# A vision tower on one core: scan tiles of (32 channels, 4 states) with repeated delta, and a convolution read from PSUM

## The chip, the cores and the metric

One core of a Trainium2 chip runs the whole program: TensorE (PE, with its weight loads PEld), VectorE (DVE), ScalarE (ACT), GpSimd (POOL), and SyncE (SP), which here issues nearly all DMAs. PE's clock is granted at one of two levels, 1.2 or 2.4 GHz; the profile gives it as a share of the higher one. The metric is the device time of one execution in microseconds (us), all in float32.

## The reference, cut to what matters

The input is 8 images of 512 tokens; H = 256. A first layer mixes four planes into hidden states; then a Mamba block, a mixture of experts, a relative attention and a modulated feed-forward follow. The change lies in the Mamba block alone (512 inner channels, 16 states):

```python
xz = x @ W_in;  x_in, z = split(xz)
u = silu(causal_conv4(x_in) + conv_b)              # 4 taps per channel
dt_lr, Bm, Cm = split(u @ W_xproj, [16, 16, 16])
delta = softplus(dt_lr @ W_dt + b_dt)              # one per token and channel
dA = exp(delta * A);  dBu = (delta * u) * Bm       # one per token, channel and state
h = dA * h + dBu                                   # along the 512 tokens
y = sum_over_states(h * Cm)
out = ((y + D_skip * u) * silu(z)) @ W_out
```

## The kernel before

The first part, `mamba_and_experts`, runs rounds r = -1 to 8, each of 32 steps k. In round r batch b = r is scanned, batch m = r - 1 has its routing and experts, and batch n = r + 1 its front (token mixing, norm, inner projection, convolution, step sizes). The order of every engine's work is written out by hand, step by step; semaphores join the engines, and each engine takes its instructions in that order.

**The scan.** A pair g = 32 b + k is a tile of 128 partitions x (2 x 512 tokens): 16 states x 8 channels on the partitions, two groups of channels in the free dimension. The 512 channels of a batch are four chunks c of 128, so a chunk has 8 pairs. delta and du = delta * u are stored to HBM (`store_chunk`, steps 26 to 29 of the round before), and `load_pair` on SP reads each pair back, 8 rows repeated for 16 states, into `du_rep` and `d_rep` (512 KB each, REP = 3 buffers), four steps ahead. The first of the two loads waits until POOL is done with the buffer, the second until ACT's last decay has read it. POOL (`inject`) multiplies `du_rep` by B, which lies repeated in `b_rep`, into `hs` (5 buffers); ACT (`decay`) makes exp(delta * A) in PSUM banks 0 and 1; DVE scans each half (`scan`, L816), and a step later multiplies both halves by C (`read`, L824), which `set_c` has put into PSUM bank 2 once for the batch. PE (`read_out`) sums over states into bank 3 after every second pair. At every eighth pair DVE applies `skip`.

**B and C** come from two groups of four matmuls (`states`) against weights whose columns are repeated eight times, at steps 24 and 25, and ACT copies each (`take_bc`).

**The front.** `x_part` (steps 10, 11, 13, 14) puts one chunk of the inner projection into PSUM bank 5; ACT (`take_x`) copies it to `xpad` and multiplies it by the last tap; DVE adds the other three taps from `xpad` for two chunks at a time (`conv`, L861, steps 13 to 18). z follows at steps 16, 18, 26 and 29, `low_rank` at 21, `step_size` with ACT's `take_dt` at 22 and 23, ACT's Exp and Ln (`soften`, `logarithm`) at 24, POOL's `discretise` at 25 to 28. All of these, the front's mean and the routing's `turn` share bank 5.

**The experts.** `expert_up` on PE (step k for j = k - 9), tanh on ACT, the product on DVE a step later, for routed ones POOL's `share`, then `expert_down`. SP loads weights (`wud`, 5 buffers) and the combination weights spread over partitions (`ring`). At the start of a round PE has the token matmuls (steps 0 to 3, after DVE's `expert_end` in step 0) and `project` (step 1), on which DVE's `residual` in step 2 waits.

## Time and profile before

| | us |
|---|---|
| median of 3 runs (2637.17 to 2646.39) | 2645.59 |
| the profiled execution, its own time | 2642.39 |
| its span, first to last instruction | 2640.6 |
| DVE busy in the span | 1769.5 |
| ACT busy | 803.6 |
| POOL busy | 897.1 |
| PE busy (matmuls as modelled) | 2156.2 |

The scan of batch 0 begins at 102.2 us, that of batch 1 at 273.6, the last one ends at 1746; the experts of the last batch, the attention and the last feed-forward follow. Busy time over the whole span is a mean over stages of different kinds, so the rows below are cut by stage. The round scanned from 917.2 to 1132.8 us is looked at step by step; its step 3 begins at 943.1, step 8 at 968.6, step 13 at 1006.5, step 21 at 1062.2 and step 27 at 1104.0.

### The profile page before, as it was taken

Reading aid. Unit: us, or ns where it says so; the run is one execution under the profiler, and the core shown is the slowest. Engines: PE = TensorE matmul, PEld = TensorE weight load, DVE = VectorE, ACT = ScalarE, POOL = GpSimd, SP = SyncE. Lnnn points to the kernel's source line nnn. Section 1 sums busy time; section 2 is a strip of 40 time slices with the busy share of each in tenths; the row PEclk is TensorE's granted clock in tenths of the full one; section 3 lists DMA queues with packets and bytes.
Section 4 is the critical chain, followed back from the end, with each engine's and each line's share of the span. In section 5 each row is a group of like instructions: output and inputs, shape, how many; then the busy total and the mean of one; then the engine's idle time right before and its main releaser. Section 6 shows DMA issues by size and latency. Waiting matters only on the chain. (4 is left out here: it accounts for less than half of the span.)

```text
span 2640.6 us, 18367 instructions
## 1 busy us (share of the span) xinstructions
PE 2156.2 (82%) x5632; PEld 888.4 (34%) x5636; DVE 1769.5 (67%) x1854; ACT 803.6 (30%) x1214; POOL 897.1 (34%) x479
## 2 busy tenths in 40 slices
PE   6556678878868878887887876779899999889999
PEld 2111333332333332332333222234344444333443
DVE  2288697698689679679779769753338999833000
ACT  2344334334333433433433333321330000301211
POOL 0355345535535534644553554623000000600000
PEclk8767779979979878988987886889999999999999
DMA  3597878878888796897788888933100000566321
GB/s 114 152 237 196 233 189 224 227 202 221 234 207 212 216 237 183 225 238 199 215 232 196 211 228 202 260 95 108 40 0 0 0 0 0 215 248 241 119 80 56
DMA packets 150840, 441.74 MB, mean 167 GB/s; under 512 B 18193, under 2 KB 29897, under 8 KB 146146
## 3 DMA queue, kind: packets, MB, share of 16 engines
q1 hardware_dynamic: 146434, 416.58, 58.7%
q10 hardware_dynamic: 2304, 16.78, 1.5%
q0 software_dynamic: 2016, 7.34, 0.7%
q8 instruction: 41, 0.67, 0.1%
q14 instruction: 45, 0.37, 0.1%
HBM read 399.48 MB, written 41.16 MB: 167 GB/s over the span
## 5 line engine op out<-in xcount | busy, mean ns | idle before, releaser
L366 POOL TENSOR_TENSOR hs<-du_rep,b_rep 128x1024 f32<-128x1024 f32 x256 | 609.9, 2385 | 691.5 <-DMA du_rep<-du_d 410.8
L816 DVE TENSOR_TENSOR_SCAN hs<-ps,hs 128x512 f32<-128x512 f32 x512 | 605.0, 1209 | 214.7 <-ACT ps L406 205.2
L406 ACT ACTIVATE ps<-d_rep,a_rep 128x512 f32<-128x512 f32 x512 | 347.4, 687 | 486.3 <-DVE hs L816 285.9
L575 PE MATMUL ps<-mx,wud 128*128 128x512 f32 x512 | 282.2, 679 | 104.6 <-DMA wud<-in_wud_dram 53.2
L575 PE MATMUL ps<-hs,sel 128*32 128x512 f32 x1024 | 176.0, 767 | 167.8 <-DVE hs L824 167.8
L824 DVE TENSOR_TENSOR hs<-hs,ps 128x1024 f32<-128x1024 f32 x256 | 308.3, 1204 | 0.0
L575 PE MATMUL ps<-m_act,wud 128*128 128x512 f32 x512 | 248.5, 611 | 0.5 <-POOL m_act L374 0.5
L374 POOL TENSOR_TENSOR m_act<-m_act,ring 128x512 f32<-128x512 f32 x128 | 166.2, 1298 | 211.0 <-DMA ring<-comb_d 110.6
L488 ACT ACTIVATE m_act<-ps 128x512 f32<-128x512 f32 x160 | 95.3, 596 | 356.2 <-PE ps L575 356.1
L852 DVE SCALAR_TENSOR_TENSOR m_act<-m_act,ps 128x512 f32<-128x512 f32 x160 | 107.1, 670 | 142.0 <-ACT m_act L488 141.8
L575 PEld LDWEIGHTS ps<-mx,wud 128*128 128x128 f32 x512 | 100.3, 208 | 255.4 <-issue 178.4
L575 PE MATMUL ps<-mx,sup_w 128*128 128x512 f32 x128 | 101.9, 945 | 80.6 <-DVE m_act L852 80.6
L1762 DVE SCALAR_TENSOR_TENSOR x_in<-ps,mb,hT 128x512 f32<-128x512 f32 x16 | 11.3, 746 | 210.2 <-PE ps L1562 210.2
L575 PEld LDWEIGHTS ps<-m_act,wud 128*128 128x128 f32 x512 | 95.3, 195 | 156.6 <-issue 151.4
L575 PE MATMUL ps<-xn,w_in 128*128 128x512 f32 x256 | 134.4, 651 | 9.4 <-DVE zg L837 3.8
L1536 POOL MEMSET base_f<- 128x128 f32 x1 | 0.2, 205 | 410.3 <-POOLq L1073 410.3
L1093 PE MATMUL ps<-prod,heads 128*128 128x512 f32 x256 | 121.6, 606 | 9.1 <-DVE prod L1318 8.2
L1093 PE MATMUL ps<-w_row,unheads 128*128 128x512 f32 x256 | 120.2, 595 | 3.7 <-DVE part L1345 3.6
L575 PEld LDWEIGHTS ps<-hs,sel 128*32 128x32 f32 x1024 | 22.5, 121 | 285.9 <-DVE hs L824 190.0
L861 DVE SCALAR_TENSOR_TENSOR u_raw<-xpad,taps,u_raw 128x512 f32<-128x512 f32 x96 | 110.7, 1192 | 9.2 <-ACT u_raw L451 9.1
L1555 POOL DMA_DIRECT2D out_dram<-x_in x8 | 5.7, 718 | 319.8 <-DVE x_in L1762 319.8
L1562 PE MATMUL ps<-xn_f,tw 128*128 128x512 f32 x256 | 111.3, 592 | 2.4 <-DVE mixed L1755 2.4
(191 smaller groups left out, 2856.5 us busy)
## 6 DMA issues: line engine op xcount, KB each, us to landing
du_rep<-du_d SPq DMA_DIRECT2D x256, 512.0 KB, 8.9
d_rep<-delta_d SPq DMA_DIRECT2D x256, 512.0 KB, 7.4
wud<-in_wud_dram SPq DMA_DIRECT2D x128, 256.0 KB, 6.6
ring<-comb_d SPq DMA_DIRECT2D x128, 256.0 KB, 5.5
tw<-in_tw_dram SPq DMA_DIRECT2D x16, 1024.0 KB, 12.3
own_w<-mixed ACTq DMA_DIRECT2D x16, 1024.0 KB, 8.7
tw<-own_w SPq DMA_DIRECT2D x16, 1024.0 KB, 7.8
x_in<-in_x_dram SPq DMA_DIRECT2D x16, 512.0 KB, 11.2
```

The source lines that it names most:

```text
L366: G.tensor_tensor(hs[:, g % HS, :].rearrange("p (e t) -> p e t", e=2), du_rep[:, g % REP, :].rearrange("p (e t) -> p e t", e=2), spread_ov ...
L374: G.tensor_tensor(m_act[:, j % MA, :], m_act[:, j % MA, :], ring[:, at % CR, :], ALU.mult).then_inc(comb_pool.sem, 1)
L406: A.activation(ps[:, e, :], d_rep[:, g % REP, e * S:(e + 1) * S], ACT.Exp, scale=a_rep[:, t:t + 1])\
L488: A.activation(m_act[:, j % MA, :], ps[:, up_bank(m, j), :], ACT.Tanh, scale=0.5).then_inc(up_scalar.sem, 1)
L575: return nc.tensor.matmul(o, w, x, start=first, stop=last)
L816: V.tensor_tensor_scan(h, ps[:, e, :], h, 0.0, ALU.mult, ALU.add).then_inc(scan_vector.sem, 1)
L824: V.tensor_tensor(h, h, spread_over(ps[:, 2, :], 2), ALU.mult).then_inc(read_vector.sem, 1)
L852: V.scalar_tensor_tensor(v, v, 1.0, ps[:, up_bank(m, j), :], ALU.add, ALU.mult).then_inc(act_vector.sem, 1)
L861: last = V.scalar_tensor_tensor(u_raw[:, c, :], xpad[:, c, tap:tap + S], taps[:, c, tap:tap + 1], u_raw[:, c, :], ALU.mult, ALU.add)
L1093: return nc.tensor.matmul(o, w, x, start=first, stop=last)
L1562: return nc.tensor.matmul(o, w, x, start=first, stop=last)
L1762: last = V.scalar_tensor_tensor(res[:, b % 2, c, :], ps[:, 4 + 2 * (b % 2) + c, :], mb[:, FC + c, b:b + 1], hT[:, c, tok_cols(b)], ALU.add ...
```

## The change

The scan's partitions now hold 32 channels x 4 states. One tile of delta (and one of du) holds half a chunk, 32 channels x 2, repeated four times, and serves the four state groups: `load_du` and `load_delta` are issued twice a chunk each. B and C are stored as 32 rows to a new HBM tensor `bc_d`, and `load_bc` reads, for every second pair, four rows of both back, spread over 32 channels, into `bc_rep` (512 KB, 3 buffers); `inject` reads B there, and `set_c` copies C to bank 2 for every second pair instead of once a batch. The projection of u gives the step sizes' 16 rows and B and C (64 columns) in one group of four matmuls; `states` and `take_bc` go, `take_lr` copies both parts, and SP stores B and C at step 22. `read_out` takes the same selection for all.

The convolution reads PSUM: `take_x` writes only the last tap's product, and DVE adds three taps from bank 5, one chunk a step (14 to 17), each in place from column j on; `xpad` is gone. `x_part` moves to steps 13 to 16, each waiting for the convolution of the chunk before it (the first one for `comb_t`), z0 and z1 to 18 and 19, `silu_u` and the gates with them.

```diff
-            def load_pair(g):
...
-                if k % 8 == 0:
-                    sp.wait_ge(delta_stored[k // 8], 32 * (b + 1))
-                if g >= REP:
-                    sp.wait_ge(input_pool.sem, input_pool.at(*name_k(g - REP)))
-                sp.dma_start(du_rep[:, g % REP, :], replicated(du_d, b, k)).then_inc(du_loaded[g % REP], 16)
-                if g >= REP:
-                    sp.wait_ge(decay_scalar.sem, decay_scalar.at(*last_tile(g - REP)))
-                sp.dma_start(d_rep[:, g % REP, :], replicated(delta_d, b, k)).then_inc(d_loaded[g % REP], 16)
+            def spread(src, b, c, jj):
+                rows = src[b % 2, c, :, 2 * jj:2 * jj + 2, :].rearrange("q (o j) t -> q o (j t)", o=1)
+                return rows.to_broadcast([32, 4, 2 * S])
+
+            def free_half(h):
+                b, at = divmod(h - REP, 2 * DC)
+                return b, at // 2 * 8 + 6 + at % 2
...
+            def load_delta(b, c, jj):
+                h = (b * DC + c) * 2 + jj
+                sp.wait_ge(delta_stored[c], 32 * (b + 1))
+                if h >= REP:
+                    fb, fk = free_half(h)
+                    sp.wait_ge(decay_scalar.sem, decay_scalar.at(fb, f"t{2 * fk + 1}"))
+                sp.dma_start(d_rep[:, h % REP, :], spread(delta_d, b, c, jj)).then_inc(d_loaded[h % REP], 16)
+
+            def load_bc(g):
+                b, at = divmod(g, PAIRS // 2)
+                if at == 0:
+                    sp.wait_ge(bc_stored, 16 * (b + 1))
                 if g >= REP:
...
+                    fb, fat = divmod(g - REP, PAIRS // 2)
+                    sp.wait_ge(input_pool.sem, input_pool.at(fb, f"k{2 * fat + 1}"))
+                    sp.wait_ge(c_scalar.sem, c_scalar.at(fb, f"c{fat}"))
+                rows = bc_d[b % 2, 4 * (at % 4):4 * (at % 4) + 4, :].rearrange("(o n) t -> o n t", o=1)
+                sp.dma_start(bc_rep[:, g % REP, :], rows.to_broadcast([32, 4, 2 * S])).then_inc(bc_loaded[g % REP], 16)
...
+            def load_scan(at):
+
+                b, k = divmod(at + 4, PAIRS)
+                if batch(b) is not None:
+                    if k % 8 == 0:
+                        load_du(b, k // 8, 0)
+                        load_delta(b, k // 8, 0)
+                    if k % 8 == 1:
+                        load_du(b, k // 8, 1)
+                    if k % 8 == 2:
+                        load_delta(b, k // 8, 1)
+                    if k % 2 == 0:
+                        load_bc(b * (PAIRS // 2) + k // 2)
...
+                if n is not None and k == 22:
+                    sp.wait_ge(dt_scalar.sem, dt_scalar.at(n, "bc"))
+                    sp.dma_start(bc_d[n % 2].rearrange("n (x t) -> (n x) t", x=2), bc_t).then_inc(bc_stored, 16)
...
+            def set_c(b, at):
+                g = b * (PAIRS // 2) + at
+                if g:
+                    pb, pk = pair_of(2 * g - 1)
+                    act.wait_ge(read_vector.sem, read_vector.at(pb, f"k{pk}"))
+                act.wait_ge(bc_loaded[g % REP], 16 * (g // REP + 1))
+                A.activation(ps[:, 2, :], bc_rep[:, g % REP, S:], ACT.Copy).then_inc(c_scalar.sem, 1)
...
-                A.activation(xpad[:, c, TAPS - 1:], ps[:, 5, :], ACT.Copy).then_inc(x_scalar.sem, 1)
-                act.wait_ge(x_scalar.sem, x_scalar.at(n, f"x{c}"))
-                A.activation(u_raw[:, c, :], xpad[:, c, TAPS - 1:], ACT.Identity,
+                A.activation(u_raw[:, c, :], ps[:, 5, :], ACT.Identity,
...
+                if n:
+                    act.wait_ge(bc_stored, 16 * n)
+                A.activation(bc_t, ps[32:64, 5, :], ACT.Copy).then_inc(dt_scalar.sem, 1)
...
             def x_part(m, n, c):
-                if c == 0:
+                if c:
+                    pe.wait_ge(conv_vector.sem, conv_vector.at(n, f"x{c - 1}{TAPS - 1}"))
+                else:
                     pe.wait_ge(front_vector.sem, front_vector.at(n, "xn"))
                     if m is not None:
-                        pe.wait_ge(route_scalar.sem, route_scalar.at(m, "e"))
-                elif c == 2 and m is not None:
-                    pe.wait_ge(route_scalar.sem, route_scalar.at(m, "comb_t"))
-                else:
-                    pe.wait_ge(x_scalar.sem, x_scalar.at(n, f"x{c - 1}"))
+                        pe.wait_ge(route_scalar.sem, route_scalar.at(m, "comb_t"))
...
-                    last = mm(ps[0:NS, 5, :], w_x[:, c, 2 * P:], u[:, n % 2, c, :], c == 0, c == DC - 1)
+                    last = mm(ps[0:64, 5, :], w_x[:, c, :], u[:, n % 2, c, :], c == 0, c == DC - 1)
...
+            def conv(n, c):
+                dve.wait_ge(x_scalar.sem, x_scalar.at(n, f"tap{c}"))
+                for j in range(1, TAPS):
+                    if j > 1:
+                        dve.wait_ge(conv_vector.sem, conv_vector.at(n, f"x{c}{j - 1}"))
+                    V.scalar_tensor_tensor(u_raw[:, c, j:], ps[:, 5, 0:S - j], taps[:, c, TAPS - 1 - j:TAPS - j],
+                                           u_raw[:, c, j:], ALU.mult, ALU.add).then_inc(conv_vector.sem, 1)
```

## Rows read from the trace of the kernel before

**Rows 1.** Busy us (instructions) per engine by stage, then clock, DMA share, GB/s.

```profile
102.20:273.60 171.40, 85.36 (x228) 26.38 (x228) 130.72 (x122) 69.54 (x101) 85.61 (x40) 0.68 0.86 221
273.60:1561.80 1288.20, 1045.30 (x2880) 416.94 (x2880) 1024.50 (x1085) 493.17 (x744) 636.78 (x336) 0.86 0.82 216
1561.80:1746.00 184.20, 126.58 (x356) 48.07 (x356) 147.68 (x162) 57.73 (x91) 93.43 (x47) 0.81 0.91 227
```

**Rows 2.** Waits, whole program: who waited for whom, us, times, longest us.

```profile
POOL hs L366 <- DMA du_rep<-du_d: 410.8, 133, 7.3
ACT ps L406 <- DMA d_rep<-delta_d: 199.6, 48, 8.8
```

**Rows 3.** Waits of DVE in the round from 917.2 to 1132.8 us.

```profile
DVE hs L816 <- ACT ps L406: 27.1, 11, 5.8
DVE inv L950 <- ACT inv L443: 2.2, 1, 2.2
```

**Rows 4.** Busy us as in rows 1 (PE, PEld, DVE, ACT, POOL), same round.

```profile
917.20:943.10 25.90, 22.66 (x60) 9.35 (x61) 14.04 (x15) 4.61 (x8) 7.04 (x3) 0.93 0.90 228
943.10:968.60 25.50, 19.24 (x77) 11.86 (x76) 20.60 (x20) 13.00 (x19) 11.76 (x5) 0.73 1.00 245
1006.50:1062.20 55.70, 47.13 (x131) 16.87 (x131) 52.73 (x51) 22.00 (x34) 29.13 (x16) 0.91 0.77 205
1062.20:1104.00 41.80, 39.58 (x96) 14.10 (x94) 26.89 (x27) 22.28 (x32) 25.61 (x16) 0.96 0.88 232
1104.00:1132.80 28.80, 21.67 (x62) 7.51 (x60) 19.51 (x19) 9.11 (x15) 18.24 (x12) 0.88 0.71 214
```

**Rows 5.** Timeline, steps 0 to 2: start us, us, what [idle before <-releaser].

```profile
929.29 7.03 PE L575 MATMUL ps<-u,w_out 128*128 128x512 f32 x16
933.91 1.30 ACT L406 ACTIVATE ps<-d_rep,a_rep 128x512 f32<-128x512 f32 x2 [8.84 <-DMA d_rep<-delta_d]
936.95 1.22 DVE L841 SCALAR_TENSOR_TENSOR hT<-ps,hT 128x1024 f32<-128x1024 f32 x1
```

**Rows 6.** Timeline of PE, steps 25 to 29.

```profile
1099.13 3.60 PE L575 MATMUL ps<-u,w_x 128*128 128x512 f32 x8
1117.88 3.75 PE L575 MATMUL ps<-mx,wud 128*128 128x512 f32 x4 [5.37 <-DMA wud<-in_wud_dram]
```

**Rows 7.** The copy of C by line: duration ns min/median/max.

```profile
L413 ACT ACTIVATE ps<-c_rep x8: 579/580/582, 110.5 to 1567.6; 128x512 f32<-128x512 f32 x8
```

**Rows 8.** The tile of delta, issue to landing; the page's DMA issues.

```profile
DMA to landing us min/median/max: 4.4/7.4/19.7
ring<-comb_d SPq DMA_DIRECT2D x128, 256.0 KB, 5.5
```

**Rows 9.** Taps, ACT's first tap (ns min/median/max), the page's expert product (mean ns).

```profile
L861 DVE SCALAR_TENSOR_TENSOR u_raw<-xpad,taps,u_raw x96: 736/747/2842, 44.1 to 1475.5; 128x512 f32<-128x512 f32 x96
L451 ACT ACTIVATE u_raw<-xpad,tap_b,taps x32: 812/814/818, 40.6 to 1451.4; 128x512 f32<-128x512 f32 x32
L852 DVE SCALAR_TENSOR_TENSOR m_act<-m_act,ps 128x512 f32<-128x512 f32 x160 | 107.1, 670 | 142.0 <-ACT m_act L488 141.8
```

**Rows 10.** Timeline, steps 13 and 14.

```profile
1009.82 5.11 POOL L366 TENSOR_TENSOR hs<-du_rep,b_rep 128x1024 f32<-128x1024 f32 x2 [12.88 <-PE ps L575]
1010.52 4.96 DVE L861 SCALAR_TENSOR_TENSOR u_raw<-xpad,taps,u_raw 128x512 f32<-128x512 f32 x2
1016.06 1.88 PE L575 MATMUL ps<-xn,w_in 128*128 128x512 f32 x4
```

**Rows 11.** Timeline of the prologue, before any scan.

```profile
43.27 1.98 PE L575 MATMUL ps<-xn,w_in 128*128 128x512 f32 x4 [0.69 <-ACT xpad L449]
59.22 5.30 PE L575 MATMUL ps<-u,w_x 128*16 128x512 f32 x8 [2.89 <-DVE u L869]
```

**Rows 12.** DMA, 1640 to 1742 us: packets; the queue's share of 16 engines.

```profile
DMA packets 9035, 24.85 MB, mean 244 GB/s; under 512 B 1016, under 2 KB 1016, under 8 KB 9031
q1 hardware_dynamic: 9031, 24.80, 97.4%
```

More of the change, by code:

```diff
@@ L169, in mamba_and_experts @@
     du_loaded = [sem(f"du_loaded{i}") for i in range(REP)]
+    bc_loaded = [sem(f"bc_loaded{i}") for i in range(REP)]
     wud_loaded = [sem(f"wud_loaded{i}") for i in range(WR)]
@@ L172, in mamba_and_experts @@
     delta_stored = [sem(f"delta_stored{c}") for c in range(DC)]
+    bc_stored = sem("bc_stored")
     comb_stored = sem("comb_stored")
-    setup_vector = Steps(sem("setup_vector"), [f"tok{k}" for k in range(XC)] + ["tap", "tapb", "cap", "aneg", "ones", "pad"])
+    setup_vector = Steps(sem("setup_vector"), [f"tok{k}" for k in range(XC)] + ["tap", "tapb", "cap", "aneg", "ones"])
     setup_scalar = Steps(sem("setup_scalar"), ["aexp"])
@@ L190, in mamba_and_experts @@
     route_scalar = Steps(sem("route_scalar"), ["sq", "std", "e", "comb_t"])
[L191 removed]
+    x_scalar = Steps(sem("x_scalar"), [f"tap{c}" for c in range(DC)])
     z_scalar = Steps(sem("z_scalar"), ["th0", "th1", "th2", "raw", "th3"])
     u_scalar = Steps(sem("u_scalar"), ["th0", "th1"])
[L194 to L196 removed]
+    dt_scalar = Steps(sem("dt_scalar"), ["lr", "bc"] + [n for c in range(DC) for n in (f"abs{c}", f"pos{c}")] + ["exp", "ln"])
+    c_scalar = Steps(sem("c_scalar"), [f"c{i}" for i in range(PAIRS // 2)])
     decay_scalar = Steps(sem("decay_scalar"), [f"t{t}" for t in range(2 * PAIRS)])
@@ L200, in mamba_and_experts @@
     front_vector = Steps(sem("front_vector"), ["xc", "inv", "xn"])
-    conv_vector = Steps(sem("conv_vector"), [f"{h}{j}" for h in range(2) for j in range(1, TAPS)])
+    conv_vector = Steps(sem("conv_vector"), [f"x{c}{j}" for c in range(DC) for j in range(1, TAPS)])
     u_vector = Steps(sem("u_vector"), ["u0", "u1"])
@@ L476, in logarithm @@
                 A.activation(delta[:], delta[:], ACT.Ln, bias=1.0).then_inc(dt_scalar.sem, 1)
-            def take_bc(n, name, dst):
-                act.wait_ge(bc_tensor.sem, bc_tensor.at(n, name))
-                A.activation(dst, ps[:, 5, :], ACT.Copy).then_inc(bc_scalar.sem, 1)
             def expert(m, j):
@@ L551, in after @@
                         logarithm(n)
-                    if k == 25:
-                        take_bc(n, "b", b_rep[:, n % 2, :])
                     if k == 26:
@@ L852, in expert @@
                 V.scalar_tensor_tensor(v, v, 1.0, ps[:, up_bank(m, j), :], ALU.add, ALU.mult).then_inc(act_vector.sem, 1)
-            def conv(n, h, j):
-                tap = TAPS - 1 - j
-                if j > 1:
-                    dve.wait_ge(conv_vector.sem, conv_vector.at(n, f"{h}{j - 1}"))
-                else:
-                    dve.wait_ge(x_scalar.sem, x_scalar.at(n, f"tap{2 * h + 1}"))
-                for c in (2 * h, 2 * h + 1):
-                    last = V.scalar_tensor_tensor(u_raw[:, c, :], xpad[:, c, tap:tap + S], taps[:, c, tap:tap + 1],
-                                                  u_raw[:, c, :], ALU.mult, ALU.add)
-                last.then_inc(conv_vector.sem, 1)
+            def conv(n, c):
[5 more added lines that the diff above has]
+                                           u_raw[:, c, j:], ALU.mult, ALU.add).then_inc(conv_vector.sem, 1)
             def silu_u(n, h):
```

147 lines of the change are left out of this document (56 added, 91 removed).

## The prediction

> **What bounds the kernel now.** I read the busy time by stage first [rows 1]. Batch 0 is scanned alone (171.4 us), then come six rounds of 1288.2 / 6 = 214.7 us in which batch r is scanned, batch r - 1 has its experts and batch r + 1 its front, then batch 7 with the experts of batch 6 (184.2 us). DVE is busy 130.7, 1024.5 / 6 = 170.8 and 147.7 us of these, so it stands idle 41, 44 and 36 us in them, while the DMA share is 0.82 to 0.91 [rows 1]. The waits over the whole program name the DMA twice: POOL waits 410.8 us for `du_rep`, ACT 199.6 us for `d_rep` [rows 2]. POOL runs ahead of DVE, so its waits cost little; DVE waits mostly for the decay that ACT makes (27.1 of 44.7 us in the round that I take as the pattern) [rows 3]. Where in a round that is, the windows tell [rows 4]: steps 0 to 2 (25.9 us, DVE busy 14.0), 3 to 7 (25.5, 20.6), 13 to 20 (55.7, 52.7), 21 to 26 (41.8, 26.9), 27 to 31 (28.8, 19.5). Only the third of these is DVE's. In steps 21 to 26 PE is busy 39.6 of 41.8 us, so that stretch is PE's and its round trips with ACT.
>
> **Part 1: fewer bytes for the scan.** Before, a batch reads 32 pairs x 2 x 512 KB; after, 8 halves x 2 x 512 KB and 16 groups of B and C x 512 KB: 64 transfers become 32. A round moves 216 GB/s x 214.7 us = 46 MB [rows 1]; 32 x 0.52 MB less are some 30 MB, and over 199 us that is 150 GB/s.
> What DVE gets of it depends on what is late next. I follow the one round.
> Steps 0 to 2: ACT waits 8.84 us for `d_rep` [rows 5]. But DVE's residual in step 2 needs `project`, which PE starts after the token matmuls, at 929.29, and ends at 936.3 [rows 5]; that run begins when DVE has done `expert_end` in step 0, and the change moves none of it. Without any DMA wait step 2 still can't end before 936.3 + 1.2 (residual) + 1.2 (scan) = 938.8; step 3 began at 943.1. Gain 4.3 us of 11.9 idle. Bounds: 0 (PE a little later) and 11.9.
> Steps 3 to 7: DVE's 20.6 us and the 2.2 us for which it waits for the square root's `inv` [rows 3], against 25.5: gain 2.7, from 0 to 4.9.
> Steps 27 to 31: PE waits 5.37 us for `wud` [rows 6], whose issue stood on SP behind a `d_rep` wait and whose transfer met the stores of delta. SP no longer waits for a decay every step, so it issues earlier and lands sooner. By hand, with the expert chain (two matmul groups of 1.7 us on PE a step, tanh 0.6) and POOL's four discretisations as the next limits, the five steps take 22.4 us: gain 6.4.
> Steps 8 to 12: POOL's injections come sooner and lock fewer of the router's operations: gain 1, from 0 to 2.
> **Part 2: B and C as rows.** The two `states` groups leave PE, 3.6 us each [rows 6], with ACT's two copies behind them. They stand in steps 24 and 25, where ACT has Exp, two table loads and Ln to do anyway. Added there: a copy of B and C beside `take_lr` (0.6), on which `step_size` waits, and one of the new copies of C (0.58 [rows 7]) ahead of Exp. So +1 in steps 22 to 25, and -2 in step 26, which no longer waits for `b_rep`: gain 1.
> The 15 more copies of C a batch are 8.7 us of ACT. Each waits for DVE's `read` and must be done before the next even `read`; DVE has a scan of 1.2 us between that and the next use of ACT's decay, so I cost them at nothing. ACT's queue behind it holds the expert's tanh, which waits for PE until later. Without that cover each costs up to 0.58 us, 9 us a round.
> SP: loads of a second half wait for the injection or the decay of the third half back, and wud, ring and B/C stand behind that in SP's queue. The half of delta is asked for after step 8c - 3 and needed by the decay for step 8c + 1, with three steps of about 4 us, so 11 us, between; landing took 4.4 to 19.7 us, median 7.4, in today's crowded queue [rows 8]. The B/C load has no row; its 4 KB rows are read by 32 partitions. The nearest are `ring`, one row for all partitions, 5.5 us for 256 KB, and `d_rep` itself. I take 7 and nothing exposed.
> **Part 3: convolution from PSUM.** Before, 96 taps take 110.7 us, median 747 ns but up to 2842 [rows 9]: a pair took 4.96 us while POOL's two injections held on from 1009.82 to 1014.9 [rows 10]. After, each reads bank 5 as the expert's product does, at 670 ns [rows 9]: I take 0.70 each, bounds 0.67 and 0.75, so 5.4 us less of DVE a round. The Trainium skill ("Perfetto Trace Analysis", section Optimizing Scalar/DVE Operations) puts DVE's access overhead at about 60 ns in SBUF and 125 ns in PSUM, so each tap would be dearer than an undisturbed one of today by an estimated 65 ns; no row of this trace shows PSUM dearer. By that page the sum below would come out about 13 us longer.
> But bank 5 is now held through the taps: `x_part` c waits for conv c - 1, tap c for `x_part` c, conv c for the tap. A link is PE 1.9 (after the expert's 1.7), ACT 0.8 [rows 9] (0.6 if it takes what the other copies take), DVE 2.1: 6.5 us, and a DVE step with its conv is 6.2. And the first `x_part` now waits for `comb_t`, so it starts where the third one stands today, at 1016.06 [rows 10]. Followed through these links and the experts' work between them, conv 3 ends some 6 us sooner than now, but z0, its gate, z1 and its gate then stand behind it instead of beside it, and `low_rank` starts when it does now. Gain in steps 13 to 20: 0, from -4 (PE at half clock) to +5.
> **Part 4: the prologue.** With nothing beside it the same chain is bare: four links of 5 us where now PE's 1.98 and a copy make 2.7 [rows 11], then z0 and z1 with their gates, 8 us, ahead of `low_rank`. It starts at 59.22 now [rows 11]; counted from the first group's end it would at 65.8. With 0.6 for the copy and 2 for B/C as third transfer ahead of the first injection: 9 us lost, from 4 to 14.
>
> **The sum.** A full round: 4.3 + 2.7 + 1 + 0 + 1 + 6.4 = 15.4 us, from 6 to 25; six of them 92 (36 to 150). Batch 0: DVE 130.7 - 5 for the taps + 17 of idle time that isn't the DMA's (14.9 as in steps 21 to 26, 2.2 for tables) = 143 against 171.4: 28 (20 to 36). Batch 7: the last 102 us run at 244 GB/s with 97.4% of the DMA engines [rows 12], so 250 GB/s is the ceiling; a step there needs 1.05 MB instead of 1.57, 4.2 us beside DVE's 4.1 and PE's 4.0, so 84 instead of 102; steps 0 to 2 have no tokens to wait for and give 7: together 25 (12 to 32). Sum 92 + 28 + 25 - 9 = 136. The profiled execution took 2642.4 us (span 2640.6, 1.8 around it), 3 below the median of the three runs: 2642.4 - 136 = **2506 us**. Attention and the last feed-forward are not touched.
>
> **The rivals.**
> *DVE alone sets the pace.* If the bank 5 chain hides and PE's tokens and projection run earlier, a round keeps only the idle time of steps 21 to 26: 24 us gained a round, 144 + 33 + 30 - 6 = 201, so 2441. For it: DVE is the busiest engine of the middle steps. Against: PE is busy 22.7 of 25.9 us in steps 0 to 2 [rows 4].
> *PE keeps what the DMA gives up.* The link is longer than I think, or PE falls to the lower clock more often; 4 us gained a round: 24 + 28 + 20 - 9 = 63, so 2579. For it: steps 13 to 26 have PE at 86.7 of 97.5 us [rows 4].
> *The half of delta is late.* It decides once landing takes more than the 11 us of cover. At the 16 us seen at the start of a round a boundary costs 5 us, 4 x 8 of them 160: 2506 + 160 = 2666, slower than before. For it: the 19.7 us [rows 8], and that all other loads queue behind this wait. Against: those came with 1 MB of x and a full queue, of which a third is gone.
> *B and C spread slowly*, so that the traffic doesn't fall as its bytes say: `ring` shows no such price; this goes with the second rival.
>
> **How the numbers follow.** Forecast 0.54 (2460 to 2550), DVE alone 0.20, PE keeps it 0.16, a far end of that within half a per cent 0.04, late halves 0.06. A measurement of this kernel can tell about 0.5%, 13 us, from no change. Faster 0.90, same 0.04, slower 0.06. The range takes in both faster rivals and the far ends of the rounds' bounds less their joint extremes: 2430 to 2580.
>
> **What would show it.** Right: POOL's wait for `du_rep` and ACT's for `d_rep` nearly gone, DMA share in the rounds near 0.55, rounds of 199 us, batch 0 near 143, batch 7 near 159, first scan near 111 us, taps at 0.7 us; in steps 0 to 2 DVE waiting for `project`. Wrong: DVE still waiting for decays whose ACT waits for `d_rep` at k = 1 of a chunk (late halves), DVE waiting for taps, or PE for conv, for several us a step (the link), or no idle time outside steps 21 to 26 (DVE alone).

## The result and the profile after

The changed kernel takes 2576.86 us (median of 4 runs, 2573.15 to 2580.46) against 2645.99 for the kernel before in the same comparison: a ratio of 0.9744, interval 0.9717 to 0.9771. It is faster, as forecast, but the gain is 69 us where 140 were forecast (2506); the time lies near the upper end of the stated range (2430 to 2580). In the profiled executions the spans are 2578.7 and 2640.6, 61.9 us apart. The stages (first scan, batch 0, the six full rounds, batch 7, what follows the last scan), from the starts of the scans in the trace:

| kernel | first scan | batch 0 | six rounds | batch 7 | rest | span |
|---|---|---|---|---|---|---|
| before | 102.2 | 171.4 | 1288.2 | 184.2 | 894.6 | 2640.6 |
| after | 121.0 | 158.8 | 1235.6 | 162.5 | 900.8 | 2578.7 |
| gain | -18.8 | 12.6 | 52.6 | 21.7 | -6.2 | 61.9 |
| forecast | -9 | 28 | 92 | 25 | 0 | 136 |

The busy time by stage of the kernel after, as in [rows 1]: the rounds move 145 GB/s, as forecast (150), but the DMA share has fallen from 0.82 to 0.43, further than the forecast 0.55, and the granted clock of PE from 0.86 to 0.84.

```profile
121.00:279.80 158.80, 75.26 (x212) 22.95 (x212) 130.38 (x122) 75.06 (x110) 85.12 (x40) 0.65 0.39 133
279.80:1515.40 1235.60, 1024.80 (x2784) 410.73 (x2784) 994.11 (x1085) 529.86 (x804) 631.99 (x338) 0.84 0.43 145
1515.40:1677.90 162.50, 120.67 (x356) 47.28 (x356) 150.29 (x162) 67.59 (x106) 91.80 (x47) 0.82 0.43 145
```

The waits over the whole program, as in [rows 2]. POOL's 410.8 us for `du_rep` are 8.7 now, ACT's 199.6 for `d_rep` 57.4; POOL waits longer for PE instead (373.5 us, 280.3 before), and DVE still waits 120.1 us for decays (205.2 before) and 104.8 for the expert's tanh (141.8 before):

```profile
POOL hs L392 <- PE ps L597: 373.5, 53, 12.2
...
DVE hs L822 <- ACT ps L433: 120.1, 57, 8.9
...
DVE m_act L858 <- ACT m_act L514: 104.8, 48, 3.6
...
ACT ps L433 <- DMA d_rep<-delta_d: 57.4, 9, 12.8
...
POOL hs L392 <- DMA du_rep<-du_d: 8.7, 4, 4.1
```

One full round in the windows of [rows 4] (steps 0 to 2, 3 to 7, 8 to 12, 13 to 20, 21 to 26, 27 to 31):

```profile
901.00:922.50 21.50, 19.07 (x51) 7.63 (x52) 15.86 (x15) 5.73 (x9) 9.35 (x5) 0.92 0.65 232
922.50:946.80 24.30, 20.76 (x82) 12.37 (x81) 21.24 (x21) 13.84 (x20) 12.92 (x6) 0.76 0.40 141
946.80:981.70 34.90, 23.49 (x57) 10.63 (x57) 34.09 (x53) 10.46 (x17) 9.33 (x4) 0.65 0.18 61
981.70:1039.90 58.20, 49.74 (x138) 18.22 (x137) 48.42 (x52) 24.34 (x38) 27.45 (x15) 0.90 0.44 147
1039.90:1082.10 42.20, 35.69 (x83) 12.53 (x80) 26.84 (x27) 23.45 (x34) 23.83 (x14) 0.88 0.43 127
1082.10:1105.80 23.70, 21.61 (x62) 7.10 (x61) 19.40 (x20) 10.51 (x17) 22.50 (x15) 0.93 0.60 219
```

Against the round of before the six stretches gain 4.4, 1.2, 3.0, -2.5, -0.4 and 5.1 us, 10.8 in all (forecast 4.3, 2.7, 1, 0, 1, 6.4: 15.4). In steps 13 to 20 DVE has 4.3 us less to do than before and takes 2.5 longer.

The taps went as costed, 0.75 instead of 0.70 us, and the copies of C are as dear as before; no engine is shown waiting for the latter. Duration in ns, min/median/max, by line (the first line answers to the first of [rows 9], the second to [rows 7]):

```profile
L865 DVE SCALAR_TENSOR_TENSOR u_raw<-ps,taps,u_raw x96: 737/748/751, 43.2 to 1426.3; 128x511 f32<-128x511 f32 x32, 128x510 f32<-128x510 f32 x32, 128x509 f32<-128x509 f32 x32
...
L442 ACT ACTIVATE ps<-bc_rep x128: 573/601/602, 132.1 to 1673.5; 128x512 f32<-128x512 f32 x128
```

### The profile page after: what moved, and what is told of

The parts are those of the page before. It is cut to its first block and busy times, and to the rows that moved or that the text cites. A ratio compares the mean times of both kernels' runs of the same rounds, so it can differ in the third digit from the quotient of the medians.

```text
span 2578.7 us, 18408 instructions
## 1 busy us (share of the span) xinstructions
PE 2125.0 (82%) x5508; PEld 881.2 (34%) x5508; DVE 1739.8 (67%) x1853; ACT 853.6 (33%) x1294; POOL 888.7 (34%) x479
## 5 line engine op out<-in xcount | busy, mean ns | idle before, releaser
L392 POOL TENSOR_TENSOR hs<-du_rep,bc_rep 128x1024 f32<-128x1024 f32 x256 | 604.5, 2371 | 584.3 <-PE ps L597 373.5
L822 DVE TENSOR_TENSOR_SCAN hs<-ps,hs 128x512 f32<-128x512 f32 x512 | 602.4, 1208 | 142.8 <-ACT ps L433 120.1
L858 DVE SCALAR_TENSOR_TENSOR m_act<-m_act,ps 128x512 f32<-128x512 f32 x160 | 107.4, 672 | 105.3 <-ACT m_act L514 104.8
L597 PE MATMUL ps<-mx,sup_w 128*128 128x512 f32 x128 | 111.6, 1026 | 70.5 <-DVE m_act L858 70.5
L597 PE MATMUL ps<-xn,w_in 128*128 128x512 f32 x256 | 143.4, 688 | 28.5 <-DVE u_raw L865 19.1
L1762 DVE SCALAR_TENSOR_TENSOR x_in<-ps,mb,hT 128x512 f32<-128x512 f32 x16 | 11.3, 746 | 211.9 <-PE ps L1562 211.9
L1562 PE MATMUL ps<-tw 128*128 128x512 f32 x256 | 111.2, 592 | 0.0
## 6 DMA issues: line engine op xcount, KB each, us to landing
tw<-in_tw_dram SPq DMA_DIRECT2D x16, 1024.0 KB, 12.6
```

What stands on the lines that cost most here:

```text
L392: G.tensor_tensor(hs[:, g % HS, :].rearrange("p (e t) -> p e t", e=2), du_rep[:, h % REP, :].rearrange("p (e t) -> p e t", e=2), spread_ov ...
L597: return nc.tensor.matmul(o, w, x, start=first, stop=last)
L822: V.tensor_tensor_scan(h, ps[:, e, :], h, 0.0, ALU.mult, ALU.add).then_inc(scan_vector.sem, 1)
L858: V.scalar_tensor_tensor(v, v, 1.0, ps[:, up_bank(m, j), :], ALU.add, ALU.mult).then_inc(act_vector.sem, 1)
L1562: return nc.tensor.matmul(o, w, x, start=first, stop=last)
```

## The experiments

The question was what took the DMA's place: the chain through bank 5, PE's work, PE's granted clock, or transfers still. Stages of every kernel that was run, in us (a single time in the last column is a kernel that ran once):

| kernel | first scan | batch 0 | six rounds | batch 7 | rest | ratio to before (interval), or one time |
|---|---|---|---|---|---|---|
| e1_scan_only | 109.9 | 161.8 | 1223.3 | 162.9 | 900.2 | 0.9653 (0.9603 to 0.9703) |
| e2_conv_only | 117.7 | 172.3 | 1288.9 | 187.0 | 895.9 | 1.0058 (1.0031 to 1.0086) |
| e3_banks | 101.9 | 158.7 | 1232.4 | 162.7 | 898.7 | 2556.2 us |
| e4_filled | 115.0 | 159.0 | 1232.4 | 162.6 | 894.2 | 2565.0 us |
| e5_spare | 119.5 | 163.8 | 1267.0 | 167.8 | 896.6 | 0.9856 (0.9813 to 0.9898) |
| e6_ahead | 119.8 | 154.7 | 1233.3 | 162.2 | 898.8 | 2570.6 us |
| e7_late_gate | 116.4 | 158.8 | 1232.5 | 163.0 | 897.9 | 2570.4 us |
| e8_light | 116.9 | 161.3 | 1183.7 | 161.0 | 894.6 | 2519.3 us |
| e9_start | 104.3 | 154.1 | 1222.8 | 160.1 | 898.0 | 0.9590 (0.9552 to 0.9628) |
| e10_project_first | 104.2 | 154.3 | 1220.0 | 158.1 | 899.7 | 0.9532 (0.9492 to 0.9571) |
| e11_filled_round | 119.2 | 158.6 | 1210.0 | 162.5 | 898.1 | 0.9630 (0.9591 to 0.9668) |
| e12_all_filled | 105.4 | 150.7 | 1175.3 | 156.2 | 894.0 | 0.9366 (0.9338 to 0.9394) |
| e13_psum_filled | 103.6 | 151.1 | 1168.8 | 158.4 | 899.4 | 0.9344 (0.9324 to 0.9363) |

### One half of the change at a time

In e1 the new scan keeps the old convolution, in e2 the old scan gets the new one. The core of e1 against the changed kernel (e2 is the reverse, on the kernel before):

```diff
-                A.activation(u_raw[:, c, :], ps[:, 5, :], ACT.Identity,
+                A.activation(xpad[:, c, TAPS - 1:], ps[:, 5, :], ACT.Copy).then_inc(x_scalar.sem, 1)
+                act.wait_ge(x_scalar.sem, x_scalar.at(n, f"x{c}"))
+                A.activation(u_raw[:, c, :], xpad[:, c, TAPS - 1:], ACT.Identity,
...
-                if 13 <= k <= 16:
-                    x_part(m, n, k - 13)
-                if k in (18, 19, 26, 29):
-                    z_part(n, (18, 19, 26, 29).index(k))
+                if k in (10, 11, 13, 14):
+                    x_part(m, n, (10, 11, 13, 14).index(k))
+                if k in (16, 18, 26, 29):
+                    z_part(n, (16, 18, 26, 29).index(k))
```

> The new scan layout (repeated delta, B and C read back) with the convolution, the order of x and z and the buffers of the kernel before. Theory, that the convolution from PSUM took back part of the gain: the prologue's links are again 2.7 us, so the first scan begins near 104 us (102.2 before, about 2 more for the transfer of B and C) and not at 121.0; batch 0 takes 159 as in the changed kernel; a round loses no time to taps and gates in steps 14 to 19 and takes about 200 instead of 204.8; batch 7 takes 162.5, the rest 897. Sum 104 + 159 + 6 x 200.5 + 162.5 + 897 + 2 = 2527 us. Rival, that PE sets the rounds whichever way the convolution is made: rounds of 204.8 as in the changed kernel, only the prologue comes back: 2576.9 - 17 = 2560 us.

> The scan layout of the kernel before, with the convolution from PSUM and its order of x and z. Theory, that the chain through bank 5 costs what the changed kernel lost: first scan near 118.5 us instead of 102.2, and each of the six rounds 3 us longer than 214.7, the rest as before: 2646 + 16 + 18 = 2680 us. Rival, that in the rounds the transfers hide the chain and the shorter taps (0.77 us against 1.15 on average) even help: 2646 + 16 - 6 x 2 = 2650 us.

Measured: the whole gain is the scan's. e1 beats the changed kernel, and e2 is slower than before by 0.6%: 15.5 us in its prologue, as its theory said, and nothing either way in its rounds (1288.9 against 1288.2), where theory and rival each expected a difference. In e1's rounds the theory falls and the rival nearly holds: 203.9 us each, 2 less than the changed kernel's 205.9, not 5. One round of e1:

```profile
885.10:1088.80 203.70, 167.65 (x464) 65.55 (x464) 173.31 (x182) 90.52 (x138) 107.55 (x57) 0.87 0.43 147
```

DVE is busy 7.4 us longer there than in the round of after (173.3 against 165.9) and the round is no longer. So a saving of DVE's work alone doesn't shorten a round. Whether the chain through bank 5 costs nothing, or costs just what the shorter taps save, these two runs can't tell.

e2 also tells where one of PE's waits comes from. Over the six rounds its steps 17, 18 and 19 take 10.4, 4.0 and 11.1 us on average, with the scan and the transfers of before; the changed kernel's take 10.4, 4.0 and 11.7, those of the kernel before 9.6, 6.5 and 6.3. PE stands idle in the same place (e2):

```profile
1062.60 3.47 PE L572 MATMUL ps<-mx,wud 128*128 128x512 f32 x4 [6.53 <-DVE m_act L846]
```

### The prologue

The changed kernel's chain, in its timeline (start us, us, what, idle before and its releaser); before, [rows 11], a group took 1.98 us and 0.69 of idle time stood ahead of it:

```profile
45.55 3.78 PE L597 MATMUL ps<-xn,w_in 128*128 128x512 f32 x4 [3.22 <-DVE u_raw L865]
...
49.37 0.78 ACT L478 ACTIVATE u_raw<-ps,tap_b,taps 128x512 f32<-128x512 f32 x1 [6.22 <-PE ps L597]
...
50.18 2.32 DVE L865 SCALAR_TENSOR_TENSOR u_raw<-ps,taps,u_raw 128x511 f32<-128x511 f32 x3 [4.69 <-ACT u_raw L478]
...
52.55 3.78 PE L597 MATMUL ps<-xn,w_in 128*128 128x512 f32 x4 [3.22 <-DVE u_raw L865]
```

A link is 7.0 us: ACT 0.78 and DVE 2.32 as costed, but PE 3.78. The granted clock is 0.50 from 38.57 to 66.42. e3 takes the wait away by giving batch 0 other banks; e4 keeps it and keeps PE busy:

```diff
+    def x_bank(n, c):
+        return 5 if n else c
...
-                if c:
+                if c and n:
                     pe.wait_ge(conv_vector.sem, conv_vector.at(n, f"x{c - 1}{TAPS - 1}"))
```

```diff
+            def idle(count):
+                for i in range(count):
+                    mm(ps[:, 0, :], w_in[:, 0, 0:P], xn[:, 0, :], True, True)
...
                 inner(n, c).then_inc(x_tensor.sem, 1)
+                if n == 0:
+                    idle(3)
```

> The changed kernel, with x of batch 0 in PSUM banks 0 to 3 and its second z in bank 4, which nothing else uses then, so that PE runs the six groups without waiting for the convolution; later batches as they are. Theory, that the wait through bank 5 makes the prologue long, itself and by dropping PE to the lower clock: the groups follow each other at 1.98 us, the convolution of the four chunks is DVE's 4 x 2.4 us, low_rank starts near 58 us instead of 76.9, the first scan near 102 instead of 121.0. Rival, that PE runs at the lower clock there whatever it waits for: six groups of 3.7 us, low_rank near 65, first scan near 109.

> The changed kernel with three more matmuls of 512 columns into the unused bank 0 behind each of the first batch's x groups and its first two z groups, so that PE isn't idle while ACT and DVE work; nothing else is changed and their results aren't used. Theory, that PE's lower clock there comes from its idle gaps of 3.2 us: the granted clock stays at 1.0, a group takes 1.98 instead of 3.78 us, a link 5.2 instead of 7.0 us, low_rank starts near 67 us instead of 76.9, the first scan near 111. Rival, that the clock has another cause: groups stay at 3.78 us, the added matmuls take 1.7 us each, a link becomes 9 us, low_rank starts near 88 us.

Measured, e3: the six groups run in one piece, `low_rank` starts at 56.71 and the first scan at 101.9, as the theory has it.

```profile
39.07 12.21 PE L603 MATMUL ps<-xn,w_in 128*128 128x512 f32 x24 [1.40 <-DVE xn L966]
56.71 5.00 PE L603 MATMUL ps<-u,w_x 128*64 128x512 f32 x8 [5.43 <-DVE zg L849]
```

e4: x with its three added matmuls takes 4.56 us, a link 5.2, and the granted clock of the stretch (third number from the end of the second fence) is 0.95:

```profile
45.81 4.56 PE L597 MATMUL ps<-xn,w_in 128*128 128x512 f32 x10 [0.65 <-DVE u_raw L873]
51.02 4.56 PE L597 MATMUL ps<-xn,w_in 128*128 128x512 f32 x10 [0.65 <-DVE u_raw L873]
```

```profile
39.12:70.21 31.09, 28.50 (x60) 11.60 (x60) 12.63 (x16) 7.70 (x9) 0.00 (x0) 0.95 0.00 1
```

From the first x group to `low_rank` the changed kernel needs 38.3 us, e4 31.1, e3 17.6, the kernel before 23.1. So the wait through the bank costs up to 21 us there, 7 of them by the clock alone. The first scan comes later than forecast in e4 (115.0, not 111) mostly because `low_rank` does (70.2, not 67); from there to the first scan e4 takes 44.8 us, the changed kernel 44.1. In the six kernels that share the changed prologue the first scan lies between 116.4 and 121.0, so up to 4.6 of the 18.8 us lost is scatter.

### Is any of it still the DMA's?

```diff
+            def load_spare(g):
+                b, k = pair_of(g)
...
+                sp.dma_start(spare_d[g % 2].rearrange("(q o) t -> q o t", o=4), spread(du_d, b, k // 8, k % 2)).then_inc(spare_loaded[g % 2], 16)
...
                 if batch(b) is not None:
+                    load_spare(b * PAIRS + k)
```

```diff
+                if b == 0 and k < 4:
+                    if k == 0:
+                        load_du(0, 0, 0)
+                        load_delta(0, 0, 0)
+                        load_bc(0)
+                        load_du(0, 0, 1)
+                        load_delta(0, 0, 1)
+                        load_bc(1)
```

> The changed kernel with one more transfer of 512 KB in each step, from du's rows to an unused buffer in HBM, so that the scan's traffic is again what it was before the change (64 transfers of 512 KB a batch); nothing reads it. Theory, that the transfers no longer set any step: they land later (du_rep 5.8 us, d_rep 6.6 us now), but rounds stay at 204.8 us, the whole within 0.5% of the changed kernel (2565 to 2590 us). Rival, that the gain of the change is that of its smaller traffic: rounds go back towards 214.7, the whole to 2630 us.

> The changed kernel with the second half of delta and du and the second group of B and C of batch 0 asked for right behind the first, ahead of the stores of chunks 2 and 3 on SP. Theory, that batch 0's first step (11.2 us, 8.9 of it waiting for d_rep) waits for these stores: the step takes about 5 us, batch 0 152 to 153 us instead of 158.8, the rest stays. Rival, that the transfers are late for their own length or that the stores then delay the next chunk: step 0 gets under 2 us shorter, or later steps lose it again; batch 0 157 or more.

Measured, e5: neither. The traffic is that of before (441.82 MB against 441.74) and rounds take 211.2 us, 5.2 more. But it is all at one place: step 0 takes 11.8 instead of 6.3 us, step 2 10.2 instead of 9.5, the other thirty are within 0.1 us of what they were or shorter. At the start of a round the stores of delta and du, 2 MB of x and the first halves meet, and ACT stands still for `d_rep` (waits from 918.8 to 946, the start of a round):

```profile
ACT ps L443 <- DMA d_rep<-delta_d: 9.9, 1, 9.9
...
DVE hs L832 <- ACT ps L443: 6.9, 1, 6.9
```

So with the old traffic the transfers bind there, and only there, and 5.2 of the 8.8 us that a round had gained are lost again. e6: step 0 of batch 0 falls from 11.2 to 2.3 us, but step 3 rises from 5.1 to 9.6, since POOL now waits for the next group of B and C (its three loads at the start of batch 0 land after 11.7 to 15.0 us):

```profile
117.42 9.24 POOL L400 TENSOR_TENSOR hs<-du_rep,bc_rep 128x1024 f32<-128x1024 f32 x4 [9.83 <-DMA bc_rep<-bc_d]
136.04 6.96 POOL L400 TENSOR_TENSOR hs<-du_rep,bc_rep 128x1024 f32<-128x1024 f32 x3 [9.38 <-DMA bc_rep<-bc_d]
```

Batch 0 gains 4.1 us, less than the theory's 6 and more than the rival's 2: the loads mostly change places.

### What PE sets in a round

```diff
-                    if k == 26:
+                    if k == 27:
                         gate_z(n, 2)
```

```diff
+                parts = 1 if j >= SC and m < B - 1 else HC
-                for c in range(HC):
+                for c in range(parts):
...
-                for o in range(HC):
+                for o in range(HC) if j < SC or j == MOE - 1 or m == B - 1 else (j % 2,):
```

> The changed kernel with ACT's tanh of the third z moved one step later in its order (behind the second decay of the step in which DVE uses it). Theory, that what keeps step 27 long is ACT, which stands waiting for PE's z (4.3 us) with the next decay behind it: step 27 takes 6 us or less instead of 8.4, rounds 202 to 203 instead of 204.8, the whole 2560 to 2566 us. Rival, that PE's queue itself (z, two expert groups and the read-out at the lower clock) sets step 27 whoever waits: rounds 204 to 205.

> The changed kernel with half of the matmuls of the routed experts left out in all batches but the last (their first projection sums one of two halves, their second one writes one of two), which takes 16 x 1.7 = 27 us off PE in each round. Theory, that PE and its round trips set the rounds from step 13 on: DVE's waits there (29 us a round for tanh, decay and gates that stand behind PE) fall by 1 to 1.5 us a step, a round takes 188 to 195 us instead of 204.8, the whole 2480 to 2520 us. Rival, that a less busy PE is granted the lower clock more often and gives it back: rounds over 200 us, a mean granted clock in the rounds below that of the changed kernel.

Measured, e7: the rival. Step 27 takes 5.2 instead of 8.5 us, step 28 7.8 instead of 4.6; rounds stay at 204.8. Who waits for PE's queue doesn't matter, it has to be worked off. e8: a round takes 197.3 us on average, 8.6 less for some 24 us of PE's work (146.7 busy against 170.4), and PE is granted less:

```profile
869.30:1067.60 198.30, 146.71 (x404) 55.20 (x402) 165.56 (x182) 88.17 (x134) 105.00 (x56) 0.83 0.44 149
```

Both expectations hold in part: the round is shorter than the rival said and longer than the theory said, and the mean clock is 0.83 instead of 0.84 (0.82 instead of 0.84 over the six rounds). That only a third of the work taken off became time, at a lower clock, is what led to the last runs. (e8 computes less than the model asks for; it serves for its time alone.)

### The start of a round, and a better start of batch 0

e9 takes e1 and mends the prologue (banks as in e3, the order of e6, x of batch 1 earlier); e10 adds a new order in steps 1 and 2:

```diff
-                    if k == 30:
+                    if k == (4 if n == 0 else 30):
```

```diff
-                if n is not None and k < 4:
-                    tokens(n, k)
                 if m is not None and k == 1:
                     project(m)
+                if n is not None and k < 4:
+                    tokens(n, k)
...
+                if k == 1 and m is not None:
+                    skip(m, 3)
                 if b is not None:
                     scan(b, k, 0)
```

> The new scan layout with the old convolution (as in e1_scan_only), and for batch 0 alone: x in PSUM banks 0 to 3 and the second z in bank 4, so that PE runs the six groups back to back; the second half of delta and du and the second group of B and C asked for ahead of the stores of chunks 2 and 3; and the second half of batch 1's input asked for at step 4 of the prologue instead of step 30, out of the way of these loads. Theory, that the start is long by waits for one bank and by transfers that bunch up there: first scan near 101 us instead of 109.9, batch 0 near 152 us instead of 161.8, rounds of 203 us as in e1_scan_only, the whole near 2540 us. Rival, that the loads only change places with the stores, as the 4 us gained in e6_ahead suggest: batch 0 158 us or more, the whole near 2550 us.

> As e9_start, and at the start of a round DVE does the last chunk's skip and gate ahead of step 1's first scan, and PE the projection ahead of the second group of token matmuls. Theory, that step 2 is long because PE takes tokens first while DVE's residual waits (3.9 us in e1_scan_only): step 2 takes 5 to 6 us instead of 8.7, the next steps stay, a round takes about 200 us, the whole 20 us less than e9_start. Rival, that PE's whole work up to the last token matmul (some 26 us without a gap) sets steps 0 to 5 in either order: what step 2 gains, steps 3 to 5 lose while ACT waits for the tokens; rounds within 1.5 us of e9_start's.

Measured, e9: 2543.4 us, near the theory's 2540; first scan 104.3, batch 0 154.1. e10: DVE waits 3.7 instead of 5.6 us for the projection, but ACT 6.2 instead of 1.6 for the tokens behind it (waits of e10, 868.7 to 903, and of e9, 870.2 to 904.7):

```profile
ACT hT L479 <- PE ps L614: 6.2, 1, 6.2
...
DVE hT L867 <- PE ps L614: 3.7, 1, 3.7
```

```profile
DVE hT L867 <- PE ps L614: 5.6, 1, 5.6
...
ACT hT L479 <- PE ps L614: 1.6, 1, 1.6
```

Steps 0 to 5 take 34.9 us after 35.6 and the six rounds 1220.0 after 1222.8: the rival. What steps 1 and 2 gain, step 4 loses (8.7 us instead of 4.5). The intervals of the two ratios overlap, but all four runs of e10 (2524.7 to 2538.1 us) lie below all four of e9 (2539.5 to 2547.6). The profiled run of e10 is the slowest of its four, so where the others gained isn't in a trace.

### The granted clock in the rounds

Steps 17 to 19 of the changed kernel, PE, DVE's product and the gate of z0. PE stood idle for 6.54 us, until DVE had done a long step 17; the next expert group takes 3.78 us, and the read-out, another group and z stand behind it:

```profile
1020.77 0.66 DVE L858 SCALAR_TENSOR_TENSOR m_act<-m_act,ps 128x512 f32<-128x512 f32 x1
...
1021.49 3.78 PE L597 MATMUL ps<-mx,wud 128*128 128x512 f32 x4 [6.54 <-DVE m_act L858]
...
1025.20 1.94 PE L597 MATMUL ps<-hs,sel 128*32 128x512 f32 x8
...
1029.04 1.88 PE L597 MATMUL ps<-xn,w_in 128*128 128x512 f32 x4
...
1031.59 0.69 DVE L843 SCALAR_TENSOR_TENSOR zg<-zg,ps 128x512 f32<-128x512 f32 x1 [3.83 <-ACT zg L454]
```

Behind step 25 lies the second such place. PE waits 4.05 us there, again for DVE's product:

```profile
1079.97 3.78 PE L597 MATMUL ps<-mx,wud 128*128 128x512 f32 x4 [4.05 <-DVE m_act L858]
```

Before, the second group of `states` stood in it, at 1099.13 for 3.60 us [rows 6], and the next expert group took 1.88. Steps 26 and 27 take 4.0 and 8.5 us now and took 6.2 and 6.3 before; so they do in e2, which keeps that group.

e11 fills both gaps with matmuls whose results are overwritten; e12 does so at six places of e10:

```diff
+            def fill(count):
+                for i in range(count):
+                    mm(ps[:, 5, :], ident[:], w_in[:, 0, 0:S], True, True)
...
+                if r >= 0 and k == 17:
+                    pe.wait_ge(conv_vector.sem, conv_vector.at(n, f"x{DC - 1}{TAPS - 1}"))
+                    fill(4)
+                if r >= 0 and k == 25:
+                    pe.wait_ge(dt_scalar.sem, dt_scalar.at(n, "pos3"))
+                    fill(4)
```

> The changed kernel with four more matmuls of 512 columns into bank 5 at the end of PE's steps 17 and 25, while the bank is free and PE waits for DVE's product (6.5 and 4.0 us idle in these two places); their results are overwritten. Theory, that PE's lower clock after these gaps makes steps 19 and 27 long (the next expert group takes 3.78 instead of 1.98 us, and the read-out, another expert group and z stand behind it): the granted clock stays at 1.0 in both places, step 19 takes 9 to 10 us instead of 11.7, step 27 about 6.6 instead of 8.5, a round 200 to 201 us instead of 204.8, the whole 2545 to 2552 us. Rival, that PE's queue in those steps is long at either clock, or that the added matmuls hold up the expert's group behind them: rounds of 204 to 206 us.

> As e10_project_first, with such matmuls (two or four of 512 columns into bank 5, overwritten later) at the end of PE's steps 5, 9, 11, 15, 17 and 25 of every round, where PE waits 2.5 to 4.9 us for DVE and the granted clock is 0.5 behind it. Theory, that the clock is what these gaps cost: 1.7 us less in each of steps 10, 13, 19 and 27 at the least, rounds of 195 to 198 us instead of 203.4, the whole 2485 to 2500 us. Rival, that DVE is busy through most of these steps and hides PE's slower groups: rounds of 201 us or more, the whole 2515 us or more.

Measured, e11: the theory, with step 19 at 10.2 and step 27 at 5.8 us on average. The added matmuls and then the group at full speed:

```profile
1002.58 5.40 PE L597 MATMUL ps<-w_in,ident 128*128 128x512 f32 x8 [2.58 <-DVE u_raw L875]
...
1007.81 1.88 PE L597 MATMUL ps<-mx,wud 128*128 128x512 f32 x4
```

Steps 18 and 19, then step 27, of the changed kernel and of e11 (the granted clock is the third number from the end):

```profile
1019.70:1035.30 15.60, 13.81 (x31) 5.25 (x32) 10.65 (x11) 5.89 (x9) 7.16 (x4) 0.75 0.26 80
1082.10:1090.50 8.40, 8.40 (x22) 2.62 (x22) 4.15 (x5) 2.36 (x4) 7.36 (x6) 0.80 0.52 185
```

```profile
1004.70:1018.90 14.20, 14.20 (x38) 5.69 (x36) 10.89 (x12) 5.89 (x9) 7.16 (x4) 0.94 0.32 93
1064.00:1069.80 5.80, 5.80 (x20) 2.39 (x13) 4.04 (x6) 2.25 (x4) 5.72 (x5) 1.00 0.35 126
```

The six rounds take 1210.0 us instead of 1235.6 (e3, e4, e6 and e7, in which nothing shortens the full rounds, took 1232.4 to 1233.3, so the gain is 22 to 26 us), with no wait of the program taken away and more work on PE. A round's mean gain is 1.5 us in step 19, 2.7 in step 27 and 1.7 in step 23, which has no added matmuls near it but runs at 1.00 instead of 0.83 all the same; why isn't shown. Step 0 gives 1.9 us back. e12: 2482.4 us, a little better than the theory's 2485. Its rounds take 195.9 us, 7.5 less than e10's 203.3, although `fill` ahead of step 13 makes that step 1.7 us longer. Of the steps that the theory named, 19 and 27 gain 2.0 us each and step 10 nothing; steps 2, 7, 11, 17 and 23, which it didn't name, gain 1.1 to 2.1. One round of e10 and one of e12:

```profile
868.70:1072.30 203.60, 168.10 (x464) 65.91 (x464) 170.57 (x182) 90.44 (x138) 107.39 (x57) 0.87 0.43 146
```

```profile
841.60:1036.00 194.40, 173.88 (x508) 69.56 (x508) 166.68 (x182) 90.50 (x138) 106.85 (x56) 0.95 0.45 152
```

### The convolution from PSUM with the clock held

e13 is e12 with the changed kernel's convolution and order, batch 0's x in free banks, and the added matmuls of steps 9 to 11 and 17 where that order leaves bank 5 free:

```diff
+                if k in (9, 10, 11) and m is not None:
+                    pe.wait_ge(route_scalar.sem, route_scalar.at(m, "e"))
+                    fill({9: 4, 10: 2, 11: 2}[k])
+                if k == 17:
+                    pe.wait_ge(conv_vector.sem, conv_vector.at(n, f"x{DC - 1}{TAPS - 1}"))
+                    fill(4)
```

> As e12_all_filled, but with the convolution from PSUM of the changed kernel (its order of x, z and taps; x of batch 0 in free banks as in e3_banks), and added matmuls at the end of PE's steps 5, 9, 10, 11, 17 and 25. Theory, that the taps' saving (some 5 us of DVE a round) was only hidden by PE's lower clock: rounds of 190 to 194 us instead of 195.9, the whole 2450 to 2472 us. Rival, that the wait from chunk to chunk through bank 5 and the round trips between PE, ACT and DVE take it whatever the clock: rounds of 195 to 198 us, the whole 2478 us or more.

Measured: 2478.7 us, rounds of 194.8 on average, 1.1 less than e12's, although DVE is busy 4.7 us less in one (162.0 against 166.7): between the two, nearer the rival, and the intervals of e12 and e13 overlap. The two don't differ in the convolution alone: e13's order leaves no free bank for added matmuls in step 15, and its step 17 takes 10.4 us where e12's takes 9.0. What DVE waits for in one round of e13 shows where the chain through bank 5 stands at a granted clock of 0.94 too, 2.8 us for z0's gate (0.3 in e12) and 1.8 for a tap:

```profile
DVE m_act L890 <- ACT m_act L528: 5.0, 3, 2.6
DVE zg L875 <- ACT zg L468: 2.8, 1, 2.8
...
DVE u_raw L897 <- ACT u_raw L492: 1.8, 1, 1.8
```

## Why the prediction was right in direction and wrong in size

**The DMA wait.** Right in the main. POOL's wait went, and landing took 3.9 to 12.6 us for delta, median 6.6, and 5.6 for B and C where 7 was assumed. The third rival, the late half, comes true at the first chunk of a batch only: in step 0 of every round ACT waits for the second half of delta, 3.2 to 4.4 us in rounds 2 to 7, 9.8 in round 1 and 12.8 in batch 0, and at none of the other 24 boundaries.

**The full rounds** are where most of the gain went: 39.4 of the 74 us short. The step that failed is the one in which I followed PE's links in steps 13 to 20 and 27 to 31 and gave each group the 1.7 to 1.9 us that it takes at the full clock, with half clock only as a bound of -4; in steps 21 to 26 I costed the `states` groups that leave PE, and not the gap that they leave. DVE runs short steps and long ones (3.96 us in step 18, 10.4 in step 17), PE stands idle behind the long ones, and the groups behind that run at the lower clock: steps 13 to 20 lost 2.5 us instead of 0, steps 21 to 26 lost 0.4 instead of gaining 1, steps 27 to 31 gained 5.1 instead of 6.4. (Steps 3 to 7 fell 1.5 us short too and steps 8 to 12 gave 2.0 more than forecast; neither was followed.) The missing bytes are not what opens these gaps. In e5, with the bytes of before, steps 18 and 19 still take 4.0 and 11.3 us and steps 26 and 27 still 4.0 and 8.4; the first gap comes with the new order of the convolution (e2 has it), the second stands where `states` stood. e11 gives 22 to 26 of the 39.4 us back with nothing but PE kept busy at two places. That is the second rival, "PE keeps what the DMA gives up", with both its mechanisms named and 2579 as its time; I gave it 0.16. What spoke for it was in [rows 4] already: the clock was 0.73 in steps 3 to 7 and 0.88 in steps 27 to 31.

One thing stays open. The kernel before has such a place too, and it was never run with added matmuls:

```profile
1045.80 3.78 PE L575 MATMUL ps<-mx,wud 128*128 128x512 f32 x4 [4.45 <-DVE m_act L852]
```

In steps 23 and 27 the lower clock is the change's (0.83 and 0.80 in the round of after, 1.00 in both before), and there e11 gives back 4.3 us a round. The 1.5 us of step 19 might have been had before the change as well.

The Trainium skill ("TensorE: Matmul & The Clock Gate", section HAM oscillation — how this bites in real kernels) describes a kernel in which every wait for a DMA between groups of matmuls let PE fall back, so that each next group began at the lower clock. The trace agrees, with a wait for DVE: 6.54 us idle, then 3.78 us for a group of 1.88. The Trainium skill mends it there by regrouping the work; e11 and e12 show that matmuls for nothing in the gap do it here.

Of the 39.4 us, 27.6 are six times the 4.6 us by which the round that I followed fell short (10.8 for 15.4). The others come from applying one round to all: it was 0.9 us longer than the mean before (5.4 in six), and the first full round after took 211.4 us, 6.6 more than the others. Most of that is its step 0 (11.1 us instead of 5.3): ACT waits 9.8 us there for the second half of delta, and DVE 7.6 for the decay.

**Steps 0 to 2** were right in size and cause, 4.4 us for 4.3: the residual waits for the projection (DVE, 4.7 us in the round of after). In the traces of e9 and e10 the order of projection and tokens only moves the wait from one step to another.

**The convolution.** The taps were sized right (0.75 us, the upper bound, 4.9 us less of DVE a round), but they bought next to nothing: e1, e2 and, with PE kept busy, e13 differ from their partners by 2 us a round at most, in either direction. That the chain through bank 5 takes back what the taps save is what the forecast's 0 for steps 13 to 20 said; the runs agree with it, but don't measure the two parts separately. The estimate from the Trainium skill ("Perfetto Trace Analysis", section Optimizing Scalar/DVE Operations) that a tap from PSUM is dearer by 65 ns is not what the runs show: 748 ns against 739 for the undisturbed taps in batch 0 before. (The 13 us that the prediction made of it come out as 11, from 96 taps of 747 + 65 - 700 ns.)

**The prologue.** The chain was named rightly and mis-sized: four links of 7.0 us, not 5.0, for the same reason as in the rounds (PE 3.78 instead of 1.98). 18.8 us instead of 9, of which up to 4.6 is scatter.

**Batch 0** gained 12.6 us, not 28. DVE is busy 130.4 us there, not 125.7: only one of that batch's taps was stretched before (2326 ns), so its 12 taps fell by 1.0 us (10.0 to 9.0) and not by 5, and other operations took that back. And 8.9 us of waiting for the second half of delta in step 0 were not in the sum: I had put B and C behind the first loads, but not the second half behind the stores of chunks 2 and 3 on SP. Asking for it earlier gave back 4.1 us (e6).

**Batch 7** (21.7 for 25) was right. **The rest** lost 6.2 us in code that is not touched; over the fifteen profiles it lies between 894.0 and 900.8 whatever the kernel, so this is scatter.

## What to carry to other kernels

When a wait is removed from a kernel whose engines take turns, cost the engine that is next at the speed that it will have then, not at the speed that it shows now: here the new order of the convolution and the matmuls taken off PE opened gaps in its work, and keeping PE busy in two of them gave back 22 to 26 of the 39 us that the full rounds fell short. Read the granted clock stretch by stretch before the sum, and where a group of matmuls follows a long wait, cost it at the lower clock; if there is a free bank, matmuls for nothing in the gap are a cheap experiment (here 48.5 us of e10's 2530.9, between the medians of two comparisons). A chain through one shared PSUM bank, less what the shorter taps save, cost a full round 2 us at most, and 15 us where nothing ran beside it.

## What the runs showed of the hardware

A filled gap can be worth more than the work that fills it. In e12 PE is busy 5.8 us longer in a round than in e10 and the round is 9.2 us shorter, with a granted clock of 0.95 instead of 0.87.

Taps that read PSUM were not stretched beside POOL: all 96 lie between 737 and 751 ns, while those that read SBUF reached 2842 beside POOL's injections [rows 9, 10]. In e1, where the new scan has the old taps, the 96 take 125.3 us instead of 71.7.

The same bytes can take different shares of the DMA engines. Before, a round moved 46.30 MB in 15506 packets with the queue at 81.7%; in e5 46.41 MB in 15563 packets took 65.2%. The transfers of before repeat a row 16 times and those of the new layout 4 times or 32 times, and e5's added ones end in HBM; which of these makes the difference was not tried.
